# Recurrent attention: probabilities times values first in a step of TensorE

**Trace summary.** One profiled execution on the slowest core, in us unless ns is written; L12 is line 12 of the kernel. 1 busy time (PEld: TensorE's weight loads), 2 busy tenths in 40 slices (PEclk: granted clock), 3 DMA queues, 4 the chain that ended last, 5 costly groups with the idle time before them and its releaser, 6 DMA issues. The chain is left out here.

```text
span 751.1 us, 19815 instructions; the slowest of 8 cores (743.8 to 751.1 us)
## 1 busy us (share of the span) xinstructions
PE 640.7 (85%) x8323; PEld 511.3 (68%) x8323; DVE 481.9 (64%) x1066; ACT 354.7 (47%) x763; POOL 254.3 (34%) x275
## 2 busy tenths in 40 slices
PE   4567889879988777988966899998999998779997
PEld 3556778768866666877854556666856666668786
DVE  3657776766775755788785575575266554356965
ACT  3456544644542213543431477653478763445421
POOL 1456434234231003331366065634036640033100
PEclk7778789999999987999999999999999999979999
DMA  8533111321220005800000000000000040000000
GB/s 184 119 89 85 47 45 46 73 71 49 53 66 3 18 2 150 289 2 0 1 1 0 1 0 3 1 1 1 0 2 1 2 172 3 1 1 0 1 29 29
DMA packets 12440, 30.79 MB, mean 41 GB/s; under 512 B 1984, under 2 KB 6848, under 8 KB 11584
## 3 DMA queue, kind: packets, MB, share of 16 engines
q1 hardware_dynamic: 12352, 29.53, 14.7%
HBM read 19.03 MB, written 2.10 MB: 28 GB/s over the span
## 5 line engine op out<-in xcount | busy, mean ns | idle before, releaser
L1712 POOL TENSOR_TENSOR c_prob<-c_prob,c_inv 128x512 f32<-128x512 f32 (+1 forms) x48 | 44.5, 931 | 82.1 <-DVE c_inv L2065 81.8
L1866 ACT ACTIVATE c_prob<-c_s_ps,c_nmax 128x256 f32<-128x256 f32 (+1 forms) x128 | 56.4, 447 | 31.4 <-DVE c_nmax L2057 31.2
L2057 DVE TENSOR_REDUCE c_nmax<-c_s_ps 128x2 f32<-128x512 f32 (+1 forms) x64 | 39.8, 622 | 43.7 <-PE c_s_ps L2308 43.5
L1003 POOL TENSOR_TENSOR a_swap<-a_swap,a_consts 128x512 f32<-128x512 f32 x16 | 24.2, 1515 | 124.8 <-DMA a_swap<-a_raw 124.8
L76 PE MATMUL a_w_ps<-a_xT_hi,a_wqk_hi 128*128 128x256 f32 x128 | 42.0, 328 | 9.9 <-ACT a_raw L1057 7.0
L1460 PE MATMUL a_w_ps<-a_v,a_pT 32*32 32x64 f32 x1024 | 20.9, 238 | 22.1 <-ACT a_v L1034 19.4
L77 PE MATMUL a_w_ps<-a_xT_hi,a_wqk_lo 128*128 128x256 f32 x128 | 38.9, 304 | 0.0
L78 PE MATMUL a_w_ps<-a_xT_lo,a_wqk_hi 128*128 128x256 f32 x128 | 38.5, 301 | 0.0
L2325 PE MATMUL c_t_ps<-c_consts,c_prob 128*128 128x128 f32 x224 | 38.4, 288 | 0.0
L1878 ACT COPY c_pT<-c_t_ps 128x512 f32<-128x512 f32 (+1 forms) x64 | 34.2, 534 | 4.8 <-PE c_ab_ps L2344 4.8
L1056 ACT ACTIVATE a_expo<-a_w_ps 128x512 f32<-128x512 f32 x32 | 19.3, 602 | 35.8 <-PE a_w_ps L78 31.5
(11 more groups left out here) (383 smaller groups left out, 2141.7 us busy)
## 6 DMA issues: line engine op xcount, KB each, us to landing
a_swap<-a_raw SPq DMA_DIRECT2D x64, 128.0 KB, 2.4
b_wgu_raw<-ffn_wgu_d SPq DMA_DIRECT2D x9, 256.0 KB, 3.0
a_wqk_raw<-attn_wqk_d SPq DMA_DIRECT2D x4, 512.0 KB, 9.1
c_w_raw<-attn_w SPq DMA_DIRECT2D x2, 1024.0 KB, 16.6
d_wgu_raw<-ffn_wgu_d SPq DMA_DIRECT2D x1, 2048.0 KB, 10.4
b_wd_raw<-ffn_wd_d SPq DMA_DIRECT2D x1, 1152.0 KB, 7.4
a_wv_raw<-attn_wv_d SPq DMA_DIRECT2D x2, 512.0 KB, 15.3
a_wo_raw<-attn_wo_d SPq DMA_DIRECT2D x2, 512.0 KB, 5.3
```

What stands on the lines that cost most here:

```text
L1712: return eng.tensor_tensor(p, p, inv[:, n % 4].unsqueeze(2).to_broadcast([P, 2, KB])[:, :, keys_], ALU.mult)
L1866: last = nc.scalar.activation(prob[:, n % 4, h, keys_of(i)], s_ps[:, n % 2, h, keys_of(i)], ACT.Exp, bias=nmax[:, n % 4, h:h + 1], accum_o ...
L2057: nc.vector.tensor_reduce(nmax[:, n % 4], s_ps[:, n % 2, :, keys_of(i)], AX.X, ALU.max, negate=True).then_inc(max_ready, 1)
```

**Starting point.**

- Time, median of 3 runs: 753.13 us (752.03 to 758.45)
- Time of the profiled execution: 753.17 us
- Span of its slowest core: 751.1 us
- Stretch from the first update of the memory to the last: 68.5 to about 265 us
- In 68 to 265 us (197.0 us): PE busy: 166.25 us
- DVE busy: 140.14 us
- ACT busy: 90.47 us
- POOL busy: 61.86 us
- Granted TensorE clock in that stretch: 0.95

**Reference program.**

```python
def step(carry, inp):
    mem, z = carry
    q_s, k_s, v_s, qn_s, kn_s = inp
    scores = jnp.einsum('bhnd,bhmd->bhnm', q_s, k_s) * SCALE
    scores = jnp.where(mask, scores, -jnp.inf)
    sdpa = jnp.einsum('bhnm,bhmd->bhnd', jax.nn.softmax(scores, axis=-1), v_s)
    sq = elu1(qn_s)
    num = jnp.einsum('bhnk,bhkv->bhnv', sq, mem)
    den = jnp.einsum('bhnk,bhk->bhn', sq, z)[..., None]
    mem_out = num / (den + 1e-06)
    out = beta * mem_out + (1.0 - beta) * sdpa
    sk = elu1(kn_s)
    prev_v = jnp.einsum('bhnk,bhkv->bhnv', sk, mem) / jnp.einsum('bhnk,bhk->bhn', sk, z)[..., None]
    mem = mem + jnp.einsum('bhnk,bhnv->bhkv', sk, v_s - prev_v)
    z = z + sk.sum(axis=2)
    return ((mem, z), out)
```

**Modification.** TensorE's list of a step began with the values of n + 2, the recall by keys of n and the product of n - 1. It now begins with the product, then the recall, then the values. The waits follow: the values wait until VectorE has read the product from the bank, and the product waits for the values' copy of the step before instead of this one's. In VectorE's list the reading of the product (`outputs`) stands ahead of the recall's rates, and the subtraction of the maximum stands ahead of the recalled values and the rotation of the keys.

```diff
             for n in STEPS:
                 elu(n + 4)
+                outputs(n - 1)
                 key_rates(n)
                 known_values(n)
-                outputs(n - 1)
                 new_values(n)
                 if n - 3 in bases:
                     x_affine(bases[n - 3])
                 softmax_max(n)
+                softmax_sub(n)
                 recalled_values(n)
                 rotate_keys(n + 4)
-                softmax_sub(n)
                 softmax_sum(n)
                 add_y(n - 2)
                 softmax_end(n)
...
                 sc_ready.wait(pe, n + 2)
                 o_mem_ready.wait(pe, n - 1)
+                o_ready.wait(pe, n - 1)
                 acc_done.wait(pe, n - 3)
...
                 pT_ready.wait(pe, n)
-                v_ready.wait(pe, n + 3)
+                v_ready.wait(pe, n + 2)
                 sc_ready.wait(pe, n + 3)
...
             for n in STEPS:
+                sdpa(n - 1)
+                recall_keys(n)
                 values(n + 2, n)
-                recall_keys(n)
-                sdpa(n - 1)
                 keys(n + 1)
```

**Effect.** New time over old: 1.0392, so slower.

The changed kernel takes 786.12 us (median of 6 runs, 782.07 to 787.98), the kernel before 752.75 us (6 runs). The ratio is 1.0392, with a 95% interval from 1.0342 to 1.0441 (the quotient of the two medians is 1.0443): slower by 33 us. The profiled execution of the change took 782.07 us, its fastest, against 753.17 us before, so the traces show 29 us of the 33.

The account below looks back on a forecast made before the run. TensorE, with the waits ahead of the product of probabilities and values, was taken to bound the step. Losses of 15 + 4 us, 3 us back and 1 us for the clock gave about 17, taken as 16: 769 us, range 757 to 780.

Parts of the forecast that it names:

- the lower clock after the longer pauses: In the recurrence's TensorE: longer pauses may lower its granted clock, 1 us more.
- The waits and the work behind the product: Recurrent attention: eight steps without output projection and five with it lose 15 + 4 = 19 us.
- the first steps: Start of the recurrence: the earlier subtraction frees them from a wait behind the key rotation, 3 us back.
- Direction and mechanism: TensorE's product: copy wait goes, transposed probabilities still bind, displaced work follows; 0.85 chance of over 1% slower.
- The way to no loss: Probabilities come earlier, eight steps lose their 1.65 us waits, 741 us; chance of over 1% faster 0.05.
- A step without output projection: TensorE's product, recall and projection end at 198.2 instead of 196.3: 1.9 us more, in eight steps.
- A step with output projection: TensorE has other work until 206.9, so the new order costs an estimated 0.8 us more, in five steps.
- The deduction: Whole kernel: the sum of about 17 us was taken as 16, since some delay hides later waits.

**Why the prediction was wrong in size.**

**Main cause.** TensorE lost the work that filled the time in which the probabilities of a step are made. In the kernel before, the value projection (1.6 us) and the recall (0.8 us) ran while ScalarE and VectorE copied the memory and worked through the softmax. Now TensorE stands idle until that chain has ended, and does both behind it, in part at its lower clock. The number that shows it: leaving four softmax instructions (1.2 us a step) out of the chain made the changed kernel 14 us faster (786.1 to 772.4 us) and the kernel before only 2 us (752.8 to 750.3 us, the wait of its product for ScalarE's copy staying at 19.4 us). Between the first and the last memory update the slowest core lost 30 us: 20.4 us more of TensorE's idle time (12.6 us of it ahead of the product) and 9.6 us in which the same 5035 products ran slower.

**The step that failed.** The forecast put the lower clock after the longer pauses at 1 us. It measured 7.7 us on the mean of the cores (9.6 us on the slowest), as the longer busy time of the same products; some of that ran where TensorE would else have waited, so what it costs in time is nearer to the 6 to 8 us that filling the gaps gave back. The waits and the work behind the product were sized better: forecast 19 us, less 3 us for the first steps, against 20.4 us more idle time.

**Point by point.**

- *Direction and mechanism: as forecast.* The forecast was that the wait for ScalarE's copy goes, that the wait for the probabilities takes its place, and that projection and recall are then paid behind the product. All three are in the trace. The way to no loss, 741 us by probabilities that come earlier (eight waits of 1.65 us would make it 740), did not happen: in a step read from both traces they come 0.16 us earlier (4.25 against 4.41 us after the update), as the exponential waits for the memory copy on ScalarE and not for the subtraction.
- *A step without output projection: forecast 1.9 us, measured 3.1 us.* The first of the eight such intervals between updates got 0.2 us shorter, the other seven 2.4 to 4.5 us longer, 21.2 us in all against 15. The estimate took all durations at the full clock, 2.4 GHz. But after the longer idle time TensorE ran more often at the lower one, 1.2 GHz: the product took 1.93 us instead of 1.10 in six steps, before in four, and where it did not, the value projection behind it could (0.63 us instead of 0.39 for 512 columns). Over the stretch of the recurrence the granted clock was 0.89 on the slowest core (66 to 292 us), before 0.95 (68 to 265 us). Products without a use, put into the gap with the order unchanged, gave 8 us back (778.1 us). I take most of that as the clock's share; 2 us of it can be shorter pauses of TensorE with no releaser in the profile (4.2 to 2.1 us on the mean of the cores). The two intervals near the end grew most, by 4.5 and 3.9 us. In the first of them TensorE stayed at the lower clock from the product to the update, and the scores waited 1.5 us for ScalarE's copy of the keys, before 0.9 us.
- *A step with output projection: forecast 0.8 us for five, measured 1.5 us for six*, 8.8 us against 4. The forecast had VectorE read the product right behind a 1.2 us ELU (the feature map of the queries and keys). In three of the six the ELU took 1.99 to 2.09 us, beside an instruction of GpSimd, and these grew by 3.3, 2.2 and 1.8 us; the other three grew by 0.3 to 0.7 us. In the second and third of them a pause inside the recall came on top (below).
- *The deduction was wrong.* From 17 us I took 16, "since some of the delay hides later waits". Nothing that I found was hidden, and further waits opened: on the mean of the cores, waits for ScalarE's copy of the keys rose from 2.9 to 6.4 us and TensorE's pauses with no releaser from 1.6 to 4.2 us. The two kinds of interval make 21.2 + 8.8 = 30 us on the slowest cores.
- *First steps, forecast 3 us back from the earlier subtraction: about 2 us, in the first interval alone.* It is 0.2 us shorter instead of 1.9 us longer: ScalarE's exponential waited 1.84 us for the subtraction behind the key rotation, and now does not. The forecast said nothing of the end of the stage (last update to the next stage's first transpose), which takes 24.9 us instead of 25.6 on the mean of the cores.

With TensorE's order changed alone the kernel took 812.5 us. So next to TensorE's new order VectorE's new order is a help of 26 us, by letting the value projection start earlier (its wait for VectorE's read is 6.0 us on the mean of the cores, and 24.2 us without), and no part of the cause. With the value projection back ahead of the product and the recall left behind it the kernel took 776.2 us. So 23 of the 33 us are there with the recall alone behind the product, although it is the smaller piece. Not all of this need be the recall's: that kernel has VectorE's new order too, which was not run with TensorE's old one, and its pauses with no releaser were 5.5 us longer than before. In a step read from that trace it costs 1.49 us, its own 0.79 us and the waits of what depends on it, the known values and through them the query projection. With VectorE's read of the product ahead of the ELU it took 780.0 us, a gain that its interval does not separate from none.

The ELU of the changed kernel beside GpSimd's work, engines in order of time, in two steps:

```profile
193.39 1.09 PE L1461 MATMUL a_w_ps<-a_v,a_pT 32*32 32x64 f32 x64 [0.89 <-DVE a_pT L1274]
193.58 1.27 POOL L1003 TENSOR_TENSOR a_swap<-a_swap,a_consts 128x512 f32<-128x512 f32 x1 [10.91 <-DMA a_swap<-a_raw]
193.84 2.09 DVE L1172 SCALAR_TENSOR_TENSOR a_sT<-a_raw,a_expo 128x1024 f32<-128x1024 f32 x1
...
195.85 0.68 DVE L1239 TENSOR_TENSOR a_o_tok<-a_w_ps,a_o_mem 128x512 f32<-128x512 f32 x1
196.70 0.44 PE L1391 MATMUL a_w_ps<-a_mem,a_sT 64*32 64x65 f32 x25 [1.63 <-issue]
197.06 0.50 PE L76 MATMUL a_w_ps<-a_wv_hi,a_xT_hi 128*128 128x512 f32 x1
```

```profile
126.53 1.99 DVE L1172 SCALAR_TENSOR_TENSOR a_sT<-a_raw,a_expo 128x1024 f32<-128x1024 f32 x1
128.43 0.68 DVE L1239 TENSOR_TENSOR a_o_tok<-a_w_ps,a_o_mem 128x512 f32<-128x512 f32 x1
...
129.17 0.50 PE L76 MATMUL a_w_ps<-a_wv_hi,a_xT_hi 128*128 128x512 f32 x1 [2.14 <-DVE a_o_tok L1239]
```

In the second step the value projection waits 2.14 us for the read behind the long ELU. In the first the read ends at 196.53, but TensorE's pause inside the recall lasts until 196.70, and the projection starts behind the recall.

The ELU of the first step lasts about 0.9 us longer than the 1.20 us of the next step, and the span of GpSimd's instruction covers its first microsecond. Of the changed kernel's twelve ELUs from 60 us on, the four that started while such an instruction of GpSimd (L1003) ran took 1.99 to 2.09 us and the others 1.20 to 1.22 us, also where that instruction started just after them; it was then the one that lasted longer, 2.27 and 2.29 us instead of 1.27. The Trainium skill's page "GPSIMD Engine Reference", section "Specifications", says that GpSimd shares its SBUF interfaces with VectorE and that the two contend where a VectorE instruction has two SBUF inputs. The ELU has two, and the trace agrees. It matters here since the value projection now waits for the read, which stood behind the ELU before, too. Other VectorE instructions got longer as well, 12 us in all for the same 298 between the first and the last update, most of them the subtraction of the maximum (mean 0.42 to 0.70 us) and the known values' subtraction (0.93 to 1.17 us); how much of it cost time was not tested.

**What to carry to other kernels.**

A wait that ends last is no sign that the work ahead of it is misplaced: before moving that work, look for the next thing the consumer needs, and count what fills the time until it is there. A chain that crosses engines (here memory copy, exponential, sum, transpose, 4.3 us) needs independent work on the waiting engine, and what is moved behind it is paid there (1.5 us for the value projection), plus the lower clock after the pause, which was here 7.7 us of the whole. When a piece of work moves, price what depends on it too: in the step read, the recall cost 1.49 us and not its own 0.8 us, as the known values and the next projection wait for it.

**What the runs showed of the hardware that I had not expected.**

With the gap ahead of the product filled with products without a use, cores 2 to 7 had a granted clock of 0.96 to 0.98 between 66 and 280 us (0.89 to 0.91 in the changed kernel), but cores 0 and 1 only 0.85 and 0.87. The other three executions of that kernel do not show this: there cores 0 and 1 had 0.95 to 0.96 over the whole run, and in the profiled one 0.91 and 0.93. On core 0 the product took 1.25 or 1.26 us in eight steps in a row, between the 1.10 and the 1.93 us seen elsewhere:

```profile
172.82 0.97 PE L1423 MATMUL a_m_ps<-a_u,a_sk 32*64 32x65 f32 x64
174.21 2.90 PE L1459 MATMUL a_w_ps<-a_wv_hi,a_wqk_hi 128*128 128x512 f32 x10
178.62 1.26 PE L1464 MATMUL a_w_ps<-a_v,a_pT 32*32 32x64 f32 x64 [1.52 <-DVE a_pT L1274]
```

On these two cores the mean granted clock was 0.80 from 66 to 206 us, and 0.96 and 0.98 on cores 2 and 3 of the same die. The ten added products took 2.90 us on core 0 and 2.55 us on core 4, in nearly the same proportion as 1.26 to 1.10 us, so the products ran at a pace between that of the two levels. The Trainium skill's page "TensorE: Matmul & The Clock Gate", section "Seeing it yourself", tells of a third state, in which a current limit gives the whole die 13/16 of the clock pulses. A granted clock of 0.80 is near that share, but the trace does not agree on the whole die, as only two of its four cores show it; the measurement decides. Whether it was this limit, and why it was these two cores, stays open.

TensorE also paused inside a run of 64 small products, with nothing in the profile that released it. In the changed kernel and in the one that reads ahead of the ELU it was after the same 39th product of the recall, for 1.63 and 1.36 us. Here is that of the changed kernel:

```profile
194.42 0.65 PE L1391 MATMUL a_w_ps<-a_mem,a_sT 64*32 64x65 f32 x39
196.70 0.44 PE L1391 MATMUL a_w_ps<-a_mem,a_sT 64*32 64x65 f32 x25 [1.63 <-issue]
```

Such pauses sum to 5.0 us in the changed kernel's recall on the slowest core (2.2 us before). On the mean of the eight cores they are 4.2 us in the stage, 1.6 us before, 7.1 us with the value projection back ahead of the product and 2.1 us with the gap filled, so 2 to 3 us of the change's loss lie in them. That they come at the same place of the program speaks for its instructions arriving late rather than for data, but no run tested that.
